# Three low parts of the first pair made by GpSimd from a ScalarE copy, in a batch-norm and attention kernel

**Trace summary.** How to read it: one execution, slowest core, us unless ns; L and a number is a source line. 1 busy time by engine, 2 the same in 40 slices (tenths; PEclk the granted TensorE clock), 3 DMA queues, 4 the chain that set the end, 5 groups by cost and what they waited for, 6 DMA issues and landing times.

```text
span 873.3 us, 14593 instructions
## 1 busy us (share of the span) xinstructions
PE 818.9 (94%) x3879; PEld 683.4 (78%) x3879; DVE 800.1 (92%) x966; ACT 719.3 (82%) x1040; POOL 681.1 (78%) x325
## 2 busy tenths in 40 slices
PE   1097999999999999999999999999999999999998
PEld 1075888888888888888888888888888888787877
DVE  5789999999999999999999999999999999898974
ACT  3578888898888888988888889888888898887882
POOL 0016888988888888888888889888888898787882
PEclk9999999999999999999999999999999999999999
DMA  9908788988898889888998898889888988788891
GB/s 365 410 7 218 194 230 234 249 232 213 240 238 225 231 232 253 222 219 240 231 234 225 238 244 232 218 238 235 228 229 235 252 229 218 231 222 210 213 237 67
DMA packets 80047, 199.07 MB, mean 228 GB/s; under 512 B 27125, under 2 KB 27642, under 8 KB 79994
## 3 DMA queue, kind: packets, MB, share of 16 engines
q1 hardware_dynamic: 61020, 148.41, 58.0%
q10 hardware_dynamic: 18974, 50.11, 25.2%
HBM read 48.50 MB, written 17.83 MB: 76 GB/s over the span
## 4 chain that ended last, share of the span: by engine, by line
PE 85%; DMA 5%; DVE 5%; ACT 3%; issue 2%; ACTq 1%; SPq 0%; DVEq 0%
PE value_sums L919 36%; PE scores L895 12%; PE scores L896 12%; PE scores L897 12%; PE projected L875 6%; DMA turned<-in_x 4%; DVE neg_max L688 2%; PE projected L868 2%; PE projected L870 2%; PE projected L869 1%; DVE turned L700 1%; DMA pt_low<-turned 1%; ACTq L534 1%; ACT probs L572 1%; PE scores L856 1%
## 5 line engine op out<-in xcount | busy, mean ns | idle before, releaser
L390 POOL TENSOR_TENSOR pt_low<-pt_low,pt_high 128x1024 fp32r<-128x1024 f32 x252 | 604.8, 2407 | 118.5 <-ACT pt_high L526 117.3
L688 DVE TENSOR_REDUCE neg_max<-scores 128x1 f32<-128x1024 f32 x256 | 310.3, 1212 | 26.8 <-PE scores L897 26.5
L572 ACT ACTIVATE probs<-scores,neg_max 128x1024 f32<-128x1024 f32 x254 | 283.3, 1116 | 44.9 <-DVE neg_max L688 40.1
L526 ACT CAST pt_high<-pt_low 128x1024 fp32r<-128x1024 f32 x252 | 263.7, 1047 | 64.1 <-DMA pt_low<-turned 46.4
L700 DVE STREAM_TRANSPOSE turned<-probs 128x1024 f32<-128x1024 f32 x252 | 309.0, 1226 | 1.3 <-ACT probs L572 1.3
L895 PE MATMUL scores<-u_high,y_high 128*128 128x512 f32 x512 | 206.2, 403 | 9.8 <-ACT probs L572 8.9
L896 PE MATMUL scores<-u_low,y_high 128*128 128x512 f32 x512 | 200.0, 391 | 0.0
L897 PE MATMUL scores<-u_high,y_low 128*128 128x512 f32 x512 | 199.8, 390 | 0.0
L919 PE MATMUL value_sums<-pt_high,v_high 128*128 128x512 f32 x504 | 134.9, 389 | 0.0
L919 PE MATMUL value_sums<-pt_low,v_high 128*128 128x512 f32 x504 | 134.6, 389 | 0.0
L919 PE MATMUL value_sums<-pt_high,v_low 128*128 128x512 f32 x504 | 134.6, 389 | 0.0
(11 more groups left out here) (125 smaller groups left out, 552.4 us busy)
## 6 DMA issues: line engine op xcount, KB each, us to landing
pt_low<-turned SPq DMA_DIRECT2D x630, 128.0 KB, 3.1
pt_low<-turned ACTq DMA_DIRECT2D x378, 128.0 KB, 3.6
x_in<-in_x SPq DMA_DIRECT2D x32, 512.0 KB, 5.1
inv_rows<-inverses SPq DMA_DIRECT2D x63, 256.0 KB, 3.8
out_dram<-x_in SPq DMA_DIRECT2D x31, 512.0 KB, 3.5
turned<-in_x SPq DMA_DIRECT2D x28, 512.0 KB, 7.6
inverses<-inv_blocks SPq DMA_DIRECT2D x63, 16.0 KB
out_dram<-x_in SPq DMA_DIRECT2D x2, 256.0 KB, 2.0
```

The costliest lines, as they stand in the source:

```text
L390: nc.gpsimd.tensor_tensor(slab(pt_low[:, slot, a]), raw_slab(slot, a), slab(pt_high[:, buf, a]).bitcast(F32), ALU.subtract).then_inc(pt_lo ...
L526: nc.scalar.copy(pt_high[:, buf, a].rearrange("p m i -> p (m i)"), raw_slab(slot, a)).then_inc(pt_high_ready, 1)
L572: nc.scalar.activation(prob, scores[j % 2][:, :], ACT.Exp, bias=neg_max[:, s:s + 1], scale=1.0, accum_out=row_sum[:, s:s + 1]).then_inc(ex ...
L688: nc.vector.tensor_reduce(neg_max[:, j % SMALL:j % SMALL + 1], scores[j % 2][:, :], axis=AX.X, op=ALU.max, negate=True).then_inc(max_ready, 1)
```

**Old kernel.**

- time, median of 3 runs: 874.79 us (873.8 to 878.12)
- profiled execution, its time and its span: 875.19 us, 873.3 us
- TensorE matmul busy: 818.9 us (94%)
- VectorE busy: 800.1 us (92%)
- ScalarE busy: 719.3 us (82%)
- GpSimd busy: 681.1 us (78%)

**Reference program.**

```
t = (x - mean) * rsqrt(var + EPS) * gamma + beta      # per channel; mean, var over batches and tokens
t = t.reshape(B, C, H * W).transpose(0, 2, 1)         # 32 x 1024 x 128
q, k, v = split(t @ W_kqv.T + b_kqv)
attn = softmax(einsum('bnc,bmc->bnm', q, k) / scale)
o = einsum('bnm,bmc->bnc', attn, v) @ W_proj.T + b_proj
return o (back in the layout of x) + x
```

**Patch.** For Y1 and V0 of batch 0 and Y0 of batch 1, ScalarE first writes the bank (with the bias, for `y`) as 32-bit floats to a new SBUF tile `copied`, and then the high part as before. GpSimd subtracts the high part from `copied` and writes the low part, ahead of its other work of the step; VectorE leaves these three out. The first copy waits for the low part that VectorE made of Y0, each later one until GpSimd has read the one before it; VectorE's low part of V1 of batch 0 waits until GpSimd's third is done, so that the count of `proj_low` keeps its order.

```diff
+COPIED = ((0, Y1), (0, V0), (1, Y0))
...
+        copied = sb("copied", [P, BANK])
...
+            def copied_low_part(batch, k):
+                pool.wait_ge(copied_ready, COPIED.index((batch, k)) + 1)
+                pool.wait_ge(proj_high, nth_chunk(batch, k) + 1)
+                s = slice(k % BANKS * BANK, (k % BANKS + 1) * BANK)
+                high, low = (v_high, v_low) if k >= BANKS else (y_high, y_low)
+                nc.gpsimd.tensor_tensor(low[:, batch % 2, s], copied[:, :], high[:, batch % 2, s].bitcast(F32),
+                                        ALU.subtract).then_inc(proj_low, 1)
...
-            def step(pair, phase, j, last=False):
+            def step(pair, phase, j, first=False, last=False):
                 r = j % TILES
+                if first and j < TILES:
+                    if r in OWN_LOW:
+                        copied_low_part(0, OWN_LOW[r])
+                    if r == NEXT_LOW:
+                        copied_low_part(1, Y0)
...
             for j in range(PAIR):
-                step(0, 0, j)
+                step(0, 0, j, first=True)
...
                 act.wait_ge(proj_ready, nth_chunk(batch, k) + 1)
                 bank = projected[chunk_bank(batch, k)]
+                if isinstance(batch, int) and (batch, k) in COPIED:
+                    act.wait_ge(proj_low, nth_chunk(batch, k))
+                    nc.scalar.activation(copied[:, :], bank[:, :], ACT.Identity, scale=1.0,
+                                         bias=y_bias[:, :] if k < BANKS else 0.0).then_inc(copied_ready, 1)
...
             def proj_low_part(batch, k, buf):
+                if isinstance(batch, int) and (batch, k) in COPIED:
+                    return
                 dve.wait_ge(proj_high, nth_chunk(batch, k) + 1)
+                if isinstance(batch, int) and (batch, k) == (0, V1):
+                    dve.wait_ge(proj_low, nth_chunk(batch, k))
```

More of the change, by code:

```diff
@@ L205, in attention_program @@
         proj_low = sem("proj_low")
+        copied_ready = sem("copied_ready")
         scores_ready = sem("scores_ready")
```

**After the run.** Run time went up by 1.2%.

The changed kernel takes 885.14 us (median of 6 runs, 883.12 to 887.92) against 874.45 us for the kernel before: a ratio of 1.0118, 95% interval 1.0106 to 1.0131. The forecast was 873.9 us, so the kernel became slower where it was forecast to become slightly faster, and the time lies outside the stated range.

The account below looks back on a forecast made before the run. TensorE was taken to set the pace over most of the run, with VectorE gapless in the first pair before it; starting the saturated stretch 0.9 us earlier gave 874.8 - 0.9 = 873.9 us, within 871.8 to 876.4.

Parts of the forecast that it names:

- Everything behind it only shifts: From TensorE's saturated stretch on (busy all 50.00 us from 110 to 160 us): only its earlier start counts.
- The strongest way to the other side: First pair: ScalarE's copies, 2.0 us, reach the pt_high chain, VectorE's gain stays unused; kernel ends near 876.8 us.
- The gain of 0.9 us: First pair: tile 5's maximum and the exponential at 67.01 come about 0.9 us earlier, passed on to the end.
- The costs of the pieces: First pair: three ScalarE copies of 0.68 us each, three GpSimd subtractions of about 1.27 us each.
- the 0.25 us foretold: First pair: tile 4's scores start about 0.25 us later by the new route through ScalarE and GpSimd.

**Why the prediction was wrong.**

**It looked for the cost among the operations, and it lay in the place of the code.** The main cause is that six more instructions in ScalarE's program (three copies, three waits) moved its whole loop six places on. ScalarE pauses about 0.28 us at every 128th instruction of its program; in the changed kernel one of these pauses stands right ahead of two moves of 128 KB that ScalarE issues (of turned exponentials, to `pt_low`), once in each of the four passes of the loop (an interval of 0.362 us in place of 0.077 us). The number that shows it: six empty instructions put at the head of ScalarE's program in the kernel before, and nothing else, gave 886.5 us against 874.6 us, with none of the change's work; the same six added to the changed kernel gave 871.6 us.

**How 0.28 us became 10.7 us.** The second of these moves used to be issued about 0.34 us ahead of SyncE's load of the next x (512 KB), and was now issued 0.07 us ahead of it. The trace has, for that move in the four passes of the loop:

```
kernel    load behind the move by   move lands after
before    0.33 to 0.34 us           3.86 to 3.94 us
changed   0.07 to 0.08 us           6.27 to 6.91 us
```

The kernel before shows the same thing where its own move comes late. In its straight code behind the loop a count of 128 falls right ahead of such moves (the interval there is 0.353 us); the second is issued 0.16 us behind the load and lands after 7.35 us. Its timelines of ScalarE and SyncE:

```profile
790.75 1.26 ACTq L534 DMA_DIRECT2D pt_low<-turned  x2
798.74 1.05 ACT L526 CAST pt_high<-pt_low 128x1024 fp32r<-128x1024 f32 x1 [3.91 <-DMA pt_low<-turned]
...
791.13 0.58 SPq L269 DMA_DIRECT2D x_in<-in_x  x1
```

With only the load issued about 1.2 us later, the changed kernel took 880.2 us in place of 885.1, and that move landed after 3.8 us in three of the four passes and 5.2 us in the first. So about 5 us of the loss went through the meeting; how the rest divides was not told apart. The Trainium skill, "DMA: Bandwidth & Descriptors", section "Issuing engines are not separate DMA queues", says that transfers started by different engines run on the same 16 DMA engines and interleave. The landing times agree: moves of 128 KB that one engine started landed about 3 us later once the 512 KB of another came close enough.

**The late landing then costs twice.** TensorE waited 1.2 to 1.8 us in each pass, 5.8 us in the four. And with two of its waits its granted clock fell to 0.5 (the 1.2 GHz level) for a while, with matmuls of 0.61 to 0.63 us in place of 0.39. The windows that hold these stretches, the first behind the wait that ended at 301.6 us, the others around and behind the one that ended at 760.93 us, changed kernel:

```profile
302.00:306.00 4.00, 4.00 (x12) 3.15 (x11) 3.56 (x6) 3.87 (x6) 2.75 (x3) 0.57 0.63 169
...
760.00:768.00 8.00, 7.07 (x19) 5.58 (x20) 4.35 (x6) 7.33 (x11) 6.47 (x3) 0.59 0.65 158
760.93:766.60 5.67, 5.67 (x13) 4.45 (x14) 4.33 (x6) 5.00 (x8) 5.14 (x3) 0.50 0.52 117
```

That is 4 x 0.43 = 1.7 us and 5.67 x 0.50 = 2.8 us of the profiled execution. The low clock inside the loop is not part of every run: with six empty instructions in the kernel before, TensorE waited 5.0 us in the loop and the trace has no such stretch there. The last such move of the loop is issued 8.6 us later than before (698.46 and 689.85 us); the waits and the clock make up 7.5 us of this, and the rest is not assigned. The last 4.1 us of the 12.7 by which the span grew come behind the loop. At the first count of 128 there, the pause is far longer. ScalarE of the changed kernel ends an exponential's sum at 748.7 us, the last turn that its next moves need is done at 748.7 us too, and it issues them only at 750.45:

```profile
748.51 0.19 ACT L592 ACTIVATION_READ_ACCUMULATOR probs<-scores,neg_max 128x1 f32 x1
750.45 1.23 ACTq L554 DMA_DIRECT2D pt_low<-turned  x2
...
760.93 0.79 PE L919 MATMUL scores<-u_high,y_high 128*128 128x512 f32 x1 [3.36 <-ACT probs L592]
```

By bad luck the count of 128 falls right ahead of such moves here as well. In the kernel before, the long pause stands elsewhere and costs TensorE 1.06 us:

```profile
741.19 0.68 ACT L511 ACTIVATE y_high<-projected,y_bias 128x512 fp32r<-128x512 f32 x1
745.10 1.11 ACT L572 ACTIVATE probs<-scores,neg_max 128x1024 f32<-128x1024 f32 x1 [3.23 <-issue]
```

**"Everything behind it only shifts."** This is the step of the prediction that failed: that the change can only move the begin of the stretch in which TensorE is saturated, and that everything behind it keeps its length. The prediction took the loop as immune, since TensorE was busy for all 50.00 us of a window. The runs showed in its place that the same loop, six instructions further on in ScalarE's program, has four waits of TensorE (5.8 us) that it did not have. The saturation had rested on ScalarE's move being 0.34 us ahead of a load that another engine issues, and a fully busy row does not show how near the next engine is to being late. That six was a bad number is luck: six more instructions (twelve in all) gave 871.6 us.

**The strongest way to the other side was the wrong one.** It was that the copies' 2.0 us stay on ScalarE's path and the kernel ends near 876.8 us. The copies were not the cost: with the loop back at its old place between two pauses, copies and all, the kernel took 877.3 us, TensorE did not wait once between 100 and 700 us, and the stretch from its third score tile to the last load of x in the loop took 634.13 us against 634.25 us before. That kernel had 122 empty instructions more in ScalarE's program; its remaining 2.8 us arise behind the loop, where TensorE waited 2.51 us in place of 1.92 us at one tile and then had the low clock.

**The gain of 0.9 us was mis-sized.** The prediction let VectorE's lead of 0.9 us pass on whole to the end. The costs of the pieces were right: 0.68 us for a copy, 1.27 us for GpSimd's subtraction. Of the steps, counted from the third score tile (55.95 us before, 56.09 us after), the exponential behind which the moves are issued came 0.65 us earlier (67.01 and 66.50), the first `pt_high` 0.53 us (71.39 and 71.00), and TensorE's tile at 82 us 0.30 us (82.19 and 82.03). The tile that waits for the first low part made by GpSimd came 0.30 us later (60.81 and 61.25), near the 0.25 us foretold. The reason given for passing on the full 0.9 us was that ScalarE is nearly full from the first `pt_high` on. But the chain of the changed kernel goes through landings of moves there, of 4.33 and 4.78 us, where the kernel before had one of 3.68 us, and the DMA share of 70 to 80 us rose from 0.91 to 0.98. That what VectorE released earlier waited in these landings fits this, but no run tested it.

**What to carry to other kernels.**

Where a kernel is as tight as this one, count what a change adds to each engine's program ahead of a loop, not only what it does: here six instructions outside the loop cost 1.2%. A few empty ones ahead of the loop test for it in one run (six in the kernel before made it 11.9 us slower, six more in the changed kernel gave 13.5 us back). When a wait returns once per pass at the same instruction, compare the intervals between an engine's instructions, not their durations. And where two engines issue transfers within tenths of a microsecond of each other, the one that others wait for should go first by a wait or by its place, not by chance.

**What the runs showed of the hardware that was not expected.**

- ScalarE pauses at every 128th instruction of its program (numbers near 190, 318, 446, 574 and 702), about 0.28 us, in a loop of 560 instructions and in every pass alike; where the loop stood 128 further on, the pauses stood on the same instructions as before (near 318, 446, 574, 702 and 830). The first pass, whose code runs for the first time, is no slower at this. But the first such place behind the loop cost far more in all six kernels: 1.6 to 3.9 us from one start to the next (3.9 us in the kernel before, between 741.19 and 745.10, of which 3.23 us idle). The place after that is short again (0.353 us in the kernel before). The trace shows reads of 8,192 bytes on an instruction queue near these times; why one pause is so long stays open.
- How near a load of 512 KB by another engine is decides when ScalarE's moves of 128 KB land. In the loops of the kernel before and of the changed one, a second move issued 0.34 us ahead of the load landed after 3.8 to 4.1 us (once after 4.7 us, in the changed kernel with six empty instructions); issued 0.07 us ahead, after 6.3 to 6.9 us (once 5.8 us, in the kernel before with six empty instructions). It is no gradual loss with the distance: behind the loop of the kernel before, three second moves issued 0.13 to 0.14 us ahead of the load still landed after 3.9 to 4.0 us.
- With TensorE waits of 1.77 and 3.36 us its granted clock fell to the 1.2 GHz level (average 0.57 over 4 us; 0.50 over the 5.67 us behind the second), and with one of 2.51 us too (0.86 over 12 us). After waits of 1.47 and 1.18 us it stayed at full speed, and so it did after one of 1.92 us in the kernel before. So the length of the wait alone does not tell.
